# Splitting a two-instruction copy out of PSUM around another ScalarE instruction in a chunked scan

## The chip, the cores and the metric

The kernel runs on 1 core of one Trainium2 chip. The metric is the device time of one execution in microseconds (us), taken as the median over runs; shorter is better. Engines are named as the profile names them: PE is TensorE's matmul, PEld its weight load, DVE is VectorE, ACT is ScalarE ("Scalar" below), POOL is GpSimd, SP is SyncE.

## What is computed

A gated linear recurrence, then a feed-forward network with weights and activations rounded to 4 bits, each with a residual and a layer norm. The change touches the recurrence alone:

```python
u  = gelu(x @ W_u.T + b_u) * sigmoid(x @ W_g.T + b_g)   # x: 32 sequences x 512 steps x 256
uB = einsum('btd,hd->tbh', u, Bm)
def step(s, uB_t):
    s = s @ A.T + uB_t
    y = s @ Cm.T + D
    return (s, y)
x = layernorm(x + ys)                    # ys: the y of all steps
x = layernorm(x + ffn4(x))               # fp4 weights and activations, w_gate, w_up, w_down
```

## The kernel before

The 512 steps of each sequence are cut into 16 chunks of 32 steps, so that one step of the local scan has 32 x 16 = 512 columns. Fp32 values are held as a pair of fp32r tiles, `_hi` (a copy) and `_lo` (value minus copy), and each product is three matmuls, hi x hi, lo x hi and hi x lo, over two halves of the contraction: `passes` (line 344) issues six matmuls of 128x512 for one output half.

`scan_block` runs the local scan in 16 pairs of steps (0 to 15); pair 0 is set up by hand, and `pairs` (line 249) then issues one `body` for pair 1, hardware loops for pairs 2 to 5, 6 to 12 and 13 to 14 (`SEGMENTS`: squaring a power of A and quantising weights; quantising alone; neither), and one body for pair 15. Each engine has its own program, in program order; the engines are tied by semaphores alone. "First half of pair i" below is the work on the even step 2i, "second half" that on step 2i+1.

In pair i, PE runs `project(2i)` (24 matmuls, x to u and gate), `add_b(i-1)` (12 matmuls; `w_ready` rises after each half h), `add_a2(i-1)` (12 matmuls onto the same two banks; half h waits for `w_kept`, that Scalar has copied that bank out), `project(2i+1)` (waits for `x_lo`; in pairs 1 to 5 with the 16 small matmuls of line 381 between its halves, which wait for `s_lo`), `direct(i)` (line 427), `add_ab(i)`, and so on to the next pair's `project`, which waits for `r_ready`. Pair 1 has no `add_a2`: there PE waits for both copies, then for `x_lo`, and goes on to `project(3)`.

In the same stretch Scalar runs `activate(2i)` (gelu and tanh of two halves), `x_split(2i+1)` (line 495: x_hi, 128x1024, a copy of what DVE's transpose put into PSUM), `keep_w(i-1)` (line 519: two copies of 128x512, bank SB+h into w_pair), `keep_s(i-1)` (line 528: s_hi, after `add_a2`), then `activate(2i+1)`. DVE makes x_lo (line 604) from x_hi, then u_hi and u_lo (lines 626, 629), s_lo (line 635), and in pairs 1 to 12 also rounds a piece of the weights (lines 677, 132, 133, 686, 688, 138, 143, 705). In the second half it transposes the next x (line 599), and adds PE's `direct` result to the rows (line 645, two instructions per pair, with the weight rounding's line 138 between them; they give `r_ready`). POOL adds D to one block of rows per pair (line 331), as soon as the rows' DMA lands; SP issues that DMA after the one for the next x, which waits for DVE's transpose of the second half of the pair before (`x_turned`).

The loop body of Scalar:

```python
def body(i, squaring, quantising):
    activate(2 * i)
    x_split(2 * i + 1)
    keep_w(i - 1)
    keep_s(i - 1)
    activate(2 * i + 1, squaring=i if squaring else None)
```

Of the kernel before, what the change touches and what calls it, by code (L numbers as in the profile page):

```python
# [27 lines left out]
HALVES = DIM // P  # L28
# [31 lines left out]
def need(eng, sem, value):  # L60

    if isinstance(value, int) and value <= 0:
        return
    eng.wait_ge(sem, value)
# [10 lines left out]
def one(ap, pattern, **kw):  # L75
    return ap.rearrange(pattern, **kw)
# [79 lines left out]
def scan_block(nc, allocator, sem, bank, w_pair, r_even, ident, Dbc, A2_hi, A2_lo, powT, x_tok, last_state,  # L156
               w_all, x_rows, x_blocks, W_u, b_u, W_g, b_g, A, Bm, Cm, D, w_gate, w_up, w_down):
    with ExitStack() as stack:
# [93 lines left out]
        def pairs(eng, body):  # L252

            body(1, True, True)
            for start, stop, squaring, quantising in SEGMENTS:
                with eng.Fori(start, stop) as i:
                    body(i, squaring, quantising)
            body(LAST, False, False)
# [220 lines left out]
        @block.scalar  # L479
        def _(act):  # L480
            with nc.allow_non_contiguous_dma(reason="a column of a small vector"):
                act.dma_start(bias_u[:, :], b_u.rearrange("(h p) -> p h", p=P)).then_inc(small_loaded, 16)
                act.dma_start(bias_g[:, :], b_g.rearrange("(h p) -> p h", p=P)).then_inc(small_loaded, 16)
            act.dma_start(Dbc[:, :], D.unsqueeze(0).to_broadcast([P, DIM])).then_inc(small_loaded, 16)

            def weight(i, b, turned):
                act.wait_ge(weight_turned, turned)
                act.activation(one(split[i][0][:, :, :], "p h k -> p (h k)"), bank[:, b, :], ACT.Copy,
                               scale=0.5 if i == WB else 1.0).then_inc(weight_hi, 1)

            def x_split(j):
                act.wait_ge(x_turned, j + 1)

                need(act, z_ready, 2 * j)
                act.activation(x_hi[:, :, :], bank[:, XT:XT + HALVES, :], ACT.Copy).then_inc(x_hi_ready, 1)

            def activate(j, squaring=None):
                for h in range(HALVES):
                    if squaring is not None and h == 1:
                        act.wait_ge(squared, squaring)  # L500
                        act.activation(pow_m, bank[:, SQ_M, :].rearrange("p (h k) -> p h k", h=HALVES),
                                       ACT.Copy).then_inc(power_kept, 1)
                    act.wait_ge(z_ready, 2 * j + h + 1)

                    need(act, u_lo_ready, 2 * j - 1 + h)
                    act.activation(u[:, h, :], bank[:, ZU + h, :], ACT.Gelu, bias=bias_u[:, h:h + 1])\  # L506
                        .then_inc(gelu_ready, 1)

                    need(act, u_ready, 2 * j + h)
                    act.activation(gate[:, :], bank[:, ZG + h, :], ACT.Tanh, bias=half_g[:, h:h + 1], scale=0.5)\  # L510
                        .then_inc(gate_ready, 1)

            def keep_w(i):

                for h in range(HALVES):
                    act.wait_ge(w_ready, 2 * i + h + 1)
                    dst = w_pair[:, i, h, :] if isinstance(i, int) else \
                        one(w_pair[:, bass.ds(i, 1), h, :], "p i c -> p (i c)")
                    act.activation(dst, bank[:, SB + h, :], ACT.Copy).then_inc(w_kept, 1)

            def keep_s(i):

                if isinstance(i, int) and i == 0:
                    act.wait_ge(w_ready, 2)
                else:
                    act.wait_ge(s_ready, 2 * i)
                for h in range(HALVES):
                    act.activation(s_hi[:, h, :], bank[:, SB + h, :], ACT.Copy).then_inc(s_hi_ready, 1)

            weight(WU, SB, 1)  # L530
            weight(WG, SB + 1, 2)
            act.wait_ge(small_loaded, 48)
            act.activation(half_g[:, :], bias_g[:, :], ACT.Copy, scale=0.5).then_inc(bias_ready, 1)
            x_split(0)
            act.wait_ge(bias_ready, 1)
            activate(0)
            weight(WB, SB, 3)
            act.wait_ge(weight_turned, 4)
            act.activation(ACT_f[:, :, 0:DIM], bank[:, SB + 1, :].rearrange("p (h k) -> p h k", h=HALVES), ACT.Copy)\
                .then_inc(a_turned_kept, 1)  # L540
            x_split(1)
            activate(1)
            act.wait_ge(weight_turned, 5)
            act.activation(ACT_f[:, :, DIM:2 * DIM], bank[:, SB, :].rearrange("p (h k) -> p h k", h=HALVES), ACT.Copy)\
                .then_inc(c_turned_kept, 1)
            x_split(2)
            act.wait_ge(product_ready, 1)
            act.activation(split[WAB][0][:, :, :], bank[:, SB:SB + 2, 0:DIM], ACT.Copy, scale=0.5).then_inc(weight_hi, 1)
            act.activation(split[WCB][0][:, :, :], bank[:, SB:SB + 2, DIM:2 * DIM], ACT.Copy, scale=0.5)\
                .then_inc(weight_hi, 1)  # L550
            act.wait_ge(product_ready, 2)
            act.activation(A2_hi[:, :, :], bank[:, ZU, :].rearrange("p (h k) -> p h k", h=HALVES), ACT.Copy).then_inc(weight_hi, 1)
            act.wait_ge(product_ready, 3)
            act.activation(pow_m, bank[:, ZG, :].rearrange("p (h k) -> p h k", h=HALVES), ACT.Copy)\
                .then_inc(power_kept, 1)

            def body(i, squaring, quantising):
                activate(2 * i)
                x_split(2 * i + 1)
                keep_w(i - 1)  # L560
                keep_s(i - 1)
                activate(2 * i + 1, squaring=i if squaring else None)
                if not isinstance(i, int) or i < LAST:
                    x_split(2 * i + 2)
                if quantising:
                    act.wait_ge(w_scaled, i)
                    act.activation(w_mag, w_grid, ACT.Abs, scale=ROUND).then_inc(w_mag_ready, 1)
                if isinstance(i, int) and i == LAST:

                    act.wait_ge(w_quantised, PIECES)  # L570

            pairs(act, body)
            keep_w(LAST)
            act.wait_ge(s_ready, 2 * LAST)
            act.activation(last_state, bank[:, SB:SB + HALVES, :], ACT.Copy).then_inc(last_kept, 1)
# [1003 lines left out]
```

## Time and profile before

| | |
|---|---|
| time, median of 3 runs | 1529.06 us (1529.04 to 1529.99) |
| the profiled execution | 1531.1 us, its span 1529.3 us |
| mean granted clock of PE | 0.991 |
| busy over the span: PE, PEld | 1474.5 us (96%), 1290.2 us (84%) |
| busy over the span: DVE, ACT, POOL | 1257.8 us (82%), 925.4 us (61%), 687.7 us (45%) |
| the scan | from the start to about 418 us; pairs 1 to 15 from about 49 us on |
| behind it | a short block that carries states between chunks (418 to 442 us), then the row tiles with the feed-forward part, to the end |

Times in the rows are microseconds from the span's start. In the timeline a matmul's start is what counts: matmuls are pipelined, and in an unbroken run of the 128x512 form they start about 0.233 us apart while each lasts about 0.40 us. A PEld row with idle time in brackets is a weight load that could not begin.

### The profile page before, as it was taken

How to read it: one execution, taken by the hardware profiler on the slowest of the kernel's cores; microseconds unless marked ns; L12 is line 12 of the kernel's file. 1: busy time of each engine (PE TensorE's matmuls, PEld its weight loads, DVE VectorE, ACT ScalarE, POOL GpSimd, SP SyncE). 2: the span in 40 equal slices, each digit the busy share in tenths (PEclk: the TensorE clock that was granted, in tenths of full speed). 3: DMA queues.
4: the chain of work that ended last, by engine and by line, in shares of the span. 5: the costliest groups of instructions: out<-in, count | busy, mean ns of one | idle time of the engine just before them, and what ended most of it. 6: DMA issues, size and time to landing. Idle time of an engine off the chain costs nothing.

```text
span 1529.3 us, 29267 instructions
## 1 busy us (share of the span) xinstructions
PE 1474.5 (96%) x8498; PEld 1290.2 (84%) x8498; DVE 1257.8 (82%) x2817; ACT 925.4 (61%) x2094; POOL 687.7 (45%) x1176
## 2 busy tenths in 40 slices
PE   5999999999978999999999999999999999999997
PEld 4787788787767998998998989889899899889886
DVE  3676877876458899899999999999999999999985
ACT  3343344344235777677677777777766767767765
POOL 0100110110015656656656656556566565665663
PEclk9999999999989999999999999999999999999999
DMA  7222232332100000000000000000000000000000
GB/s 163 56 56 69 55 69 57 81 69 56 35 17 5 25 26 25 25 26 21 27 24 21 27 24 21 27 21 24 27 21 24 24 24 24 23 25 24 26 25 25
DMA packets 108063, 55.07 MB, mean 36 GB/s; under 512 B 71664, under 2 KB 107760, under 8 KB 108016
## 3 DMA queue, kind: packets, MB, share of 16 engines
q1 hardware_dynamic: 107328, 54.35, 13.7%
q8 instruction: 24, 0.39, 0.1%
q10 hardware_dynamic: 688, 0.13, 0.1%
q14 instruction: 23, 0.19, 0.0%
HBM read 37.69 MB, written 16.78 MB: 36 GB/s over the span
## 4 chain that ended last, share of the span: by engine, by line
DVE 29%; POOL 16%; issue 15%; ACT 7%; PE 3%; POOLq 0%; DVEq 0%; ACTq 0%; DMA 0%
DVE h_q L153 7%; POOL h_q L1232 5%; POOL x_grid L1238 4%; DVE xT_lo L1494 3%; DVE x_tok L1497 2%; POOL h_q L1228 2%; POOL x_tok L1253 2%; DVE x_tok L138 2%; DVE x_grid L138 2%; ACT bank L1460 2%; DVE x_first L1488 2%; DVE x_tok L1549 2%; DVE x_tok L1501 2%; ACT r_even L1410 2%; ACT S_hi L1407 1%
## 5 line engine op out<-in xcount | busy, mean ns | idle before, releaser
L1275 PE MATMUL bank<-guT_hi,xT_hi 128*128 128x512 f32 (+1 forms) x768 | 299.3, 390 | 0.0
L1275 PE MATMUL bank<-guT_hi,xT_lo 128*128 128x512 f32 (+1 forms) x768 | 287.7, 375 | 0.0
L1275 PE MATMUL bank<-guT_lo,xT_hi 128*128 128x512 f32 (+1 forms) x768 | 286.6, 373 | 0.0
L1228 POOL TENSOR_TENSOR h_q<-h_q,x_tok 128x64 f32<-128x64 f32 x128 | 37.7, 295 | 368.4 <-DVE h_q L153 368.4
L331 POOL TENSOR_TENSOR r_even<-r_even,Dbc 128x1024 f32 (+1 forms) x16 | 40.3, 2521 | 348.6 <-DMA r_even<-in_L_attn_x_dram 348.6
L1371 PE MATMUL bank<-wdT_hi,hT_hi 128*128 128x256 f32 x640 | 181.1, 283 | 2.2 <-ACT hT_lo L1435 2.0
L1232 POOL TENSOR_TENSOR h_q<-h_q,x_tok 128x704 f32<-128x704 f32 x128 | 178.5, 1395 | 10.0
L1371 PE MATMUL bank<-wdT_hi,hT_lo 128*128 128x256 f32 x640 | 181.3, 283 | 0.0
L1371 PE MATMUL bank<-wdT_lo,hT_hi 128*128 128x256 f32 x640 | 181.1, 283 | 0.0
L1275 PEld LDWEIGHTS bank<-guT_lo,xT_hi 128*128 128x128 f32 x768 | 145.2, 189 | 21.6
L1275 PEld LDWEIGHTS bank<-guT_hi,xT_lo 128*128 128x128 f32 x768 | 144.5, 188 | 22.1
L1275 PEld LDWEIGHTS bank<-guT_hi,xT_hi 128*128 128x128 f32 x768 | 145.2, 189 | 18.1
L506 ACT ACTIVATE u<-bank,bias_u 128x512 f32<-128x512 f32 x64 | 44.2, 690 | 179.8 <-PE bank L344 179.8
L1387 ACT ACTIVATE squares<-r_even,x_tok 128x256 bf16 (+1 forms) x248 | 128.4, 518 | 31.4 <-DVE r_even L1521 16.5
L1402 ACT ACTIVATE hT_hi<-bank 128x256 fp32r<-128x256 f32 x128 | 49.4, 386 | 135.6 <-POOL x_tok L1255 129.7
L1267 PE MATMUL bank<-ident,h_q 128*128 128x128 f32 x768 | 126.4, 274 | 4.5 <-POOL h_q L1232 4.2
L1435 ACT ACTIVATE hT_lo<-bank 128x256 fp32r<-128x256 f32 (+1 forms) x256 | 111.7, 492 | 30.4 <-PE bank L1347 30.4
L1371 PEld LDWEIGHTS bank<-wdT_hi,hT_hi 128*128 128x128 f32 x640 | 121.8, 190 | 3.5 <-ACT hT_lo L1435 3.4
L1371 PEld LDWEIGHTS bank<-wdT_hi,hT_lo 128*128 128x128 f32 x640 | 122.5, 191 | 0.0
L1371 PEld LDWEIGHTS bank<-wdT_lo,hT_hi 128*128 128x128 f32 x640 | 122.0, 191 | 0.0
L1460 ACT ACTIVATE bank<-x_grid 128x256 f32<-128x256 f32 x128 | 49.7, 388 | 114.3 <-POOL x_grid L1238 114.1
L618 DVE SCALAR_TENSOR_TENSOR u<-gate,u 128x512 f32<-128x512 f32 x64 | 45.3, 708 | 80.1 <-ACT gate L510 79.9
(204 smaller groups left out, 4390.8 us busy)
## 6 DMA issues: line engine op xcount, KB each, us to landing
out_dram<-r_even SPq DMA_DIRECT2D x124, 128.0 KB, 1.7
x_tok<-in_L_attn_x_dram SPq DMA_DIRECT2D x116, 128.0 KB, 3.1
r_even<-in_L_attn_x_dram SPq DMA_DIRECT2D x16, 512.0 KB, 4.3
r_even<-in_L_attn_x_dram SPq DMA_DIRECT2D x60, 128.0 KB, 2.1
w_pair<-in_L_attn_x_dram SPq DMA_DIRECT2D x12, 128.0 KB, 5.2
w_all<-in_L_ffn_w_down_dram SPq DMA_DIRECT2D x1, 704.0 KB, 7.2
w_all<-in_L_ffn_w_gate_dram SPq DMA_DIRECT2D x1, 640.0 KB, 5.8
w_all<-in_L_ffn_w_up_dram SPq DMA_DIRECT2D x1, 640.0 KB, 6.1
```

Source lines behind the costliest of these rows:

```text
L138: dve.scalar_tensor_tensor(grid, mag, STEP_MIN, grid, ALU.max, ALU.add).then_inc(ready, 1)
L153: dve.scalar_tensor_tensor(mag, mag, STEP_MIN, grid, ALU.max, ALU.subtract, reverse1=True).then_inc(ready, 1)
L1228: pool.tensor_tensor(blocks16(h_q[:, INNER:KCH * P]), blocks16(h_mag[:, INNER - KLAST:INNER]), spread(h_unit[:, prev.parity, (INNER - KLAS ...
L1232: pool.tensor_tensor(blocks16(h_mag), blocks16(h_mag), spread(h_unit[:, prev.parity, :], P, INNER), ALU.mult).then_inc(h_q_ready, 1)
L1238: pool.tensor_tensor(blocks16(x_grid), blocks16(row(quant)), spread(x_inv, P, DIM), ALU.mult).then_inc(x_scaled, 1)
L1267: return pe.matmul(out, block, ident[:, :], start=first, stop=last, is_transpose=True)
L1275: mm = pe.matmul(flat[:, a:b], x[:, kh, :], w[:, kh, a:b], start=i == 0, stop=i == len(todo) - 1)
L1371: pe.matmul(bank[:, FFN, 0:DIM], a[:, c, :], w[:, c, :], start=c == 0 and i == 0, stop=False)
L1387: act.activation(squares[:, :], x, ACT.Square, bias=sums[:, now, which:which + 1], scale=-float(DIM), accum_out=var[:, now, which:which + ...
L1402: act.activation(hT_hi[:, 4:KCH, :], bank[:, HT_B, 0:2 * P].rearrange("p (c t) -> p c t", t=P), ACT.Copy).then_inc(hT_hi_ready, 1)
L1435: act.activation(part, bank[:, b, 0:part.shape[1]], ACT.Copy).then_inc(hT_lo_ready, 1)
L1460: act.activation(x_mag, x_grid, ACT.Abs, scale=ROUND).then_inc(x_mag_ready, 1)
```

## The change

`keep_w` takes the halves that it is to copy. Scalar's body copies half 0 ahead of `x_split`, and half 1 behind it. No instruction is added or removed apart from register work in the loops; nothing changes on the other engines' programs.

```diff
-            def keep_w(i):
-
-                for h in range(HALVES):
+            def keep_w(i, halves=range(HALVES)):
+
+                for h in halves:
                     act.wait_ge(w_ready, 2 * i + h + 1)
...
             def body(i, squaring, quantising):
                 activate(2 * i)
+                keep_w(i - 1, (0,))
                 x_split(2 * i + 1)
-                keep_w(i - 1)
+                keep_w(i - 1, (1,))
                 keep_s(i - 1)
```

Scalar's program in pair 1, which is written out without a loop (u, gate: `activate`; x_hi: `x_split`; w_pair: `keep_w`; s_hi: `keep_s`), the piece of the difference:

```order
 L506 ACTIVATE u<-bank,bias_u 128x512
 L510 ACTIVATE gate<-bank,half_g 128x512
-L495 ACTIVATE x_hi<-bank 128x1024
-L519 ACTIVATE w_pair<-bank 128x512 x2
+L519 ACTIVATE w_pair<-bank 128x512
+L495 ACTIVATE x_hi<-bank 128x1024
+L519 ACTIVATE w_pair<-bank 128x512
 L528 ACTIVATE s_hi<-bank 128x512 x2
 L506 ACTIVATE u<-bank,bias_u 128x512
```

The first of the two copies moved ahead of x_hi; everything else stands where it stood.

Scalar's program in the body of a loop (pairs 2 to 14), with what each row waits for, before:

```order
L510 ACTIVATE gate<-bank,half_g 128x512 [waits u_ready]
L492 REGISTER_ALU
L64 ISA [waits x_turned]
L495 ACTIVATE x_hi<-bank 128x1024 [waits z_ready]
L516 ISA
L519 ISA [waits w_ready]
L519 ACTIVATE w_pair<-bank 128x512
L516 REGISTER_ALU
L519 ISA [waits w_ready]
L519 ACTIVATE w_pair<-bank 128x512
L528 ACTIVATE s_hi<-bank 128x512 [waits s_ready]
```

and now:

```order
L510 ACTIVATE gate<-bank,half_g 128x512 [waits u_ready]
L516 ISA
L519 ISA [waits w_ready]
L519 ACTIVATE w_pair<-bank 128x512
L492 REGISTER_ALU
L64 ISA [waits x_turned]
L495 ACTIVATE x_hi<-bank 128x1024 [waits z_ready]
L516 REGISTER_ALU
L519 ISA [waits w_ready]
L519 ACTIVATE w_pair<-bank 128x512
L528 ACTIVATE s_hi<-bank 128x512 [waits s_ready]
```

The wait for `w_ready` of half 0 now stands ahead of the wait for `x_turned` and of x_hi.

## Rows read from the trace of the kernel before

**Rows 1.** Waits of PEld, 45 to 420 us: us in total, times, longest.

```profile
PEld bank L344 <- ACT w_pair L519: 9.4, 14, 1.2
```

**Rows 2.** Timeline of pair 7: start us, us, engine, line; [idle before <-releaser].

```profile
208.76 0.40 PE L344 MATMUL bank<-u_hi,wb_lo 128*128 128x512 f32 x1
...
209.31 1.03 ACT L495 ACTIVATE x_hi<-bank 128x1024 fp32r<-128x1024 f32 x1 [0.24 <-DVE bank L599]
...
210.16 0.40 PE L344 MATMUL bank<-u_hi,wb_lo 128*128 128x512 f32 x1
210.23 1.08 ACT L519 ACTIVATE w_pair<-bank 128x512 f32 x2
...
210.87 0.19 PEld L344 LDWEIGHTS bank<-s_hi,A_hi 128*128 128x128 f32 x1 [0.74 <-ACT w_pair L519]
...
211.21 0.39 PE L344 MATMUL bank<-s_lo,A_hi 128*128 128x512 f32 x1
```

**Rows 3.** Timeline of PEld at the same place of pair 15.

```profile
394.62 0.19 PEld L344 LDWEIGHTS bank<-s_hi,A_hi 128*128 128x128 f32 x1 [0.46 <-issue]
```

**Rows 4.** Timeline of pair 2, by engine.

```profile
82.08 1.23 DVE L604 TENSOR_TENSOR x_lo<-bank,x_hi 128x1024 fp32r<-128x1024 f32 x1 [0.15 <-ACT x_hi L495]
82.22 0.40 PE L344 MATMUL bank<-u_hi,wb_lo 128*128 128x512 f32 x1
...
82.75 0.60 ACT L519 ACTIVATE w_pair<-bank 128x512 f32 x1 [0.22 <-PE bank L344]
...
85.49 0.39 PE L344 MATMUL bank<-x_hi,wu_hi 128*128 128x512 f32 x1
...
86.31 1.29 DVE L635 TENSOR_TENSOR s_lo<-bank,s_hi 128x512 fp32r<-128x512 f32 x2 [0.54 <-ACT s_hi L528]
...
88.28 1.89 PE L381 MATMUL bank<-w_pair,powT 128*128 128x256 f32 x8
```

**Rows 5.** Timeline of pair 1, first half and the start of its second.

```profile
55.70 0.40 PE L344 MATMUL bank<-u_hi,wb_lo 128*128 128x512 f32 x1
55.89 1.03 ACT L495 ACTIVATE x_hi<-bank 128x1024 fp32r<-128x1024 f32 x1
56.95 1.22 DVE L604 TENSOR_TENSOR x_lo<-bank,x_hi 128x1024 fp32r<-128x1024 f32 x1 [0.15 <-ACT x_hi L495]
58.27 0.48 PE L344 MATMUL bank<-x_hi,wu_hi 128*128 128x512 f32 x1 [0.78 <-ACT w_pair L519]
60.55 1.28 DVE L635 TENSOR_TENSOR s_lo<-bank,s_hi 128x512 fp32r<-128x512 f32 x2
61.93 1.97 PE L381 MATMUL bank<-w_pair,powT 128*128 128x256 f32 x8 [0.60 <-issue]
62.06 2.48 DVE L688 TENSOR_TENSOR w_pair<-w_all,w_pair 128x352 f32<-128x352 f32 x1
```

**Rows 6.** Timeline of pair 1's end: DVE's rounding, POOL's add, PE's next project.

```profile
72.60 0.52 DVE L138 SCALAR_TENSOR_TENSOR w_pair<-w_pair 128x352 f32<-128x352 f32 x1
73.00 2.40 POOL L331 TENSOR_TENSOR r_even<-r_even,Dbc 128x1024 f32 x1 [8.84 <-DMA r_even<-in_L_attn_x_dram]
73.95 0.49 PE L344 MATMUL bank<-x_hi,wu_hi 128*128 128x512 f32 x1
```

**Rows 7.** Timeline of pair 3's end, the same instructions.

```profile
124.59 2.39 POOL L331 TENSOR_TENSOR r_even<-r_even,Dbc 128x1024 f32 x1 [23.06 <-DMA r_even<-in_L_attn_x_dram]
124.83 2.53 DVE L138 SCALAR_TENSOR_TENSOR w_pair<-w_pair 128x352 f32<-128x352 f32 x1
127.29 0.68 DVE L645 TENSOR_TENSOR r_even<-bank,r_even 128x512 f32 x1
128.19 0.49 PE L344 MATMUL bank<-x_hi,wu_hi 128*128 128x512 f32 x1 [1.70 <-DVE r_even L645]
```

**Rows 8.** Timeline of pair 2's end, DVE and POOL.

```profile
98.70 0.52 DVE L138 SCALAR_TENSOR_TENSOR w_pair<-w_pair 128x352 f32<-128x352 f32 x1
...
99.12 2.40 POOL L331 TENSOR_TENSOR r_even<-r_even,Dbc 128x1024 f32 x1 [23.72 <-DMA r_even<-in_L_attn_x_dram]
```

## The prediction

> **What bounds the kernel now.** PE is busy for 96% of the span, so I read first where it is not: the waits of PEld over the scan. There a weight load waits 14 times for Scalar's copy at line 519, 9.4 us in all, 1.2 at most [rows 1]. The longest is pair 1's, the other 13 are pairs 2 to 14, one each, at the first matmul of `add_a2`. Then the timeline of one pair, to see what this place looks like. In pair 7 the last matmul of `add_b` starts at 210.16, the weights of `add_a2` load at 210.87 after 0.74 us of waiting, and the second matmul starts at 211.21 [rows 2]. Two steps of an unbroken run take 2 x 0.233 = 0.47 us; here they took 1.05, so PE lost 0.58 us, which is the wait less 0.16. The reason stands in the Scalar rows between: Scalar was free from 209.07 (x_hi at 209.31 less the idle 0.24), PE had finished half 0 of the bank at 208.76 + 0.40 = 209.16, yet the copies started only behind x_hi, at 210.23. Between these places PE runs without a break; its other long waits in the scan, for the rows (r_even), matter below. The scan ends before the row tiles begin, so a microsecond won or lost on PE in it is one of the total.
>
> **The gain, pairs 2 to 15.** Thirteen waits are 9.4 - 1.2 = 8.2 us; less 13 x 0.16 that no stall costs, 6.1 us. Pair 15 has the same wait under another name, 0.46 us [rows 3], of which 0.30 counts. Together 6.4 us, if all of it goes. Does it? In the changed order Scalar's copy of half 0 waits for PE. In the loops such a copy starts 0.13 us behind the matmul's end (82.22 + 0.40 to 82.75) [rows 4]. In pair 7 that is 209.29, it ends at 209.89, and PE wants it at 210.16 + 0.23 = 210.39: half a microsecond to spare. The other half is behind x_hi: two copies take 1.08 us for 0.60 each, so the next instruction starts 0.48 behind one, x_hi at 209.77, the second copy 0.92 later (210.23 - 209.31) at 210.69, done at 211.29; PE wants it six matmuls in, at 211.79. No wait is left at either place.
>
> **What it delays.** Queued behind the new wait are x_hi, then x_lo on DVE, then all that DVE does up to s_lo. The worst place is pair 2 (3 to 5 are alike): half 0 ends at 82.22 - 6 x 0.233 + 0.40 = 81.22, the copy starts at 81.35, x_hi at 81.83 instead of 81.02 (x_lo at 82.08 less 0.03 less 1.03), 0.81 us later. x_lo then ends at 84.12; PE wants it at 85.49 - 0.23 = 85.26, so this is covered by `add_a2`. Ahead of s_lo DVE had 0.54 us of idle time [rows 4], so s_lo moves by at most 0.27, to end at 87.87; the products of line 381, which wait for it, want it at 88.28 - 0.23, less 0.10 for the signal, 87.95. Covered by 0.08 us; I cost it at nothing, and at four times the excess if that is wrong, some 0.5 us at most. In pairs 6 to 15 nobody wants s_lo so soon. The register work moved in the loops runs under Scalar's own instructions, nothing. No DMA is moved: SP waits for DVE's transpose, which is not behind x_hi.
>
> **The loss, pair 1.** Here there is no `add_a2`, so an early half 0 helps nobody: PE waits for both copies and for x_lo, and starts at 58.27, 0.10 behind x_lo's end (56.95 + 1.22) [rows 5]. Now the copy waits for half 0 until 55.70 + 0.40 = 56.10, up to 0.13 more; x_hi starts 0.48 behind that, between 56.58 and 56.71, instead of 55.89: 0.7 to 0.8 us later, I take 0.75. x_lo and PE's start move by that. DVE has no idle time ahead of s_lo in this pair [rows 5], so s_lo moves too, and the products at 61.93, which came 0.10 behind its end, with it. Pair 1 is 0.75 us later from there on.
>
> This runs into another engine. DVE's instruction of line 138 takes 0.52 us, but 2.53 where POOL's add began 0.24 us ahead of it: it then ended 0.38 behind POOL's end (127.36 against 126.98), the second r_even started 0.07 ahead of that end, and PE, which waits for r_even, lost 1.70 us [rows 7]. In pair 1 line 138 ran at 72.60, and POOL's add began at 73.00 [rows 6]: it got through. With 0.75 more it comes at 73.35. POOL does not move along: its rows are asked for behind a transpose that stands behind line 688, and this was itself held, 2.48 us, to 64.54 [rows 5]; started at 62.81 it is still held to the same end. So line 138 is held to 75.40 + 0.38 = 75.78, r_even ends at 75.71 + 0.68 = 76.39, and PE starts 0.22 behind it (128.19 against 127.97) at 76.61 instead of 73.95 [rows 6, 7]. Pair 1 costs 2.7 us, the 0.75 among it. Bounds: 0.75 if it is not held, 2.9 if everything takes its longer value.
>
> [...]
>
> **Sum.** -6.4 + 2.7 = -3.7 us. Against the profiled execution's own 1531.1 us (span 1529.3) that is 1527.4; the median of the runs shown lies 2.0 below the profiled one, at 1529.06, so I predict **1525.4 us**. A difference under 0.2% (3.1 us) can't be told from none here.
>
> **The rivals.**
> *Pair 1 is not held.* If POOL's add starts 0.35 us later, or the shift is smaller, line 138 gets through, and pair 1 costs 0.75: -5.6 us, 1523.4. For it: in pair 2 POOL's add began 0.42 us behind line 138 [rows 8], in pair 3 0.24 ahead of it, so this start does scatter. Against: the margin of 0.35 is wider than the 0.24 that sufficed in pair 3 [rows 7]. Chance 0.20. The Trainium skill (Perfetto Trace Analysis, "GPSIMD Engine Instruction") holds the recorded span of a GpSimd instruction to be unreliable, which speaks for this rival; by the trace alone no row decides it.
>
> *One more pair is held.* Pair 2 got through by 0.42 us. Its order of events hangs on the same transpose before and after, so it should stay; should the add come early, PE loses pair 3's 1.70 and some 0.25 at the restart: -1.8 us, 1527.3. Chance 0.15.
>
> *The copy is released late, and the kernel is slower.* If Scalar learnt of half 0 only with the end of `add_b`, x_hi and both copies would queue behind it: in pair 7 the copy would start at 210.16 + 0.40 + 0.13 = 210.69, end at 211.29, and PE start at 211.34 where it now starts at 210.87, 0.47 lost in each of 14 pairs, 6.6 us, and with pair 1's 2.7 the time is 1538.4. It decides from the point where half 0 is told over 0.5 us after its last matmul. Against: in pair 2 the second copy follows its matmul by 0.13 [rows 4]. Chance 0.05.
>
> *It does nothing for PE.* If the stall stood for something else, say the wait for s_lo that stands in the same place, only pair 1's loss is left: 1531.8. Against: in pair 7 the load starts 0.04 us behind the first copy's end, 210.23 + 0.60 [rows 2]. Chance 0.05.
>
> The forecast has the remaining 0.55.
>
> **How the numbers follow.** The forecast's own spread is the 0.5 us of the uncertain terms and the 1 us by which the shown runs differ, 1524.5 to 1526.2. The range takes in the first two rivals with the same spread: 1522.8 to 1528.2. Faster by over 0.2% is below 1526.0: most of the forecast (0.43) and nearly all of the first rival (0.19), 0.62. Within 0.2%: the rest of the forecast, the second rival and the last, 0.33. Slower: 0.05.
>
> **What would show it.** Right: no PEld wait for line 519 at `add_a2` from pair 2 on; x_hi in the loops 0.4 to 0.8 us later against PE; the project of pair 1's second half 0.75 later; line 138 of pair 1 over 2 us long, and a wait of PE for r_even of about 1.9 us behind it that was not there. Wrong: PEld waits that stay, a wait of line 381 for s_lo in pairs 2 to 5, line 138 of pair 1 at 0.52 us, or another pair's at 2.5.

## The result and the profile after

The changed kernel takes 1521.98 us (median of 7 runs, 1518.66 to 1526.33) against 1529.06 (7 runs, 1527.62 to 1531.83): ratio 0.9954, interval 0.9939 to 0.9970, which is 4.6 to 9.3 us less. The forecast was 3.7 us less, so the sign was right and the size was not; a second measurement, below, gave 0.9971 (0.9956 to 0.9986), 2.1 to 6.7 us less. The profiled execution has a span of 1521.5 us, 7.8 less than before.

The waits of PEld over the scan, changed kernel (us in total, times, longest):

```profile
PEld bank L344 <- issue: 2.5, 2, 2.1
PEld bank L344 <- DVE u_lo L630: 2.5, 1, 2.5
PEld bank L344 <- ACT w_pair L519: 1.9, 1, 1.9
```

Of the 14 waits for line 519 [rows 1] one is left, pair 1's, and it grew from 1.2 to 1.9 us. Pair 7's timeline, the place of [rows 2]:

```profile
205.52 0.40 PE L344 MATMUL bank<-u_hi,wb_lo 128*128 128x512 f32 x1
...
206.05 0.60 ACT L519 ACTIVATE w_pair<-bank 128x512 f32 x1 [0.22 <-PE bank L344]
...
206.54 1.02 ACT L495 ACTIVATE x_hi<-bank 128x1024 fp32r<-128x1024 f32 x1
...
206.92 0.40 PE L344 MATMUL bank<-u_hi,wb_lo 128*128 128x512 f32 x1
...
207.16 0.39 PE L344 MATMUL bank<-s_hi,A_hi 128*128 128x512 f32 x1
...
207.39 0.39 PE L344 MATMUL bank<-s_lo,A_hi 128*128 128x512 f32 x1
...
207.45 0.60 ACT L519 ACTIVATE w_pair<-bank 128x512 f32 x1
207.60 1.23 DVE L605 TENSOR_TENSOR x_lo<-bank,x_hi 128x1024 fp32r<-128x1024 f32 x1 [0.98 <-ACT x_hi L495]
```

The copy of half 0 starts 0.13 us behind the end of the matmul that it waits for (205.52 + 0.40), x_hi 0.49 behind the copy's start, and PE's matmuls go on in steps of 0.23 through the place where 0.58 us was lost. DVE now waits 0.98 us for x_hi instead of 0.50; nobody waits for that. Pair 1, the place of [rows 5]:

```profile
55.48 0.60 ACT L519 ACTIVATE w_pair<-bank 128x512 f32<-128x512 f32 x1
55.97 1.02 ACT L495 ACTIVATE x_hi<-bank 128x1024 fp32r<-128x1024 f32 x1
...
57.02 1.23 DVE L605 TENSOR_TENSOR x_lo<-bank,x_hi 128x1024 fp32r<-128x1024 f32 x1 [0.89 <-ACT x_hi L495]
...
58.35 0.47 PE L344 MATMUL bank<-x_hi,wu_hi 128*128 128x512 f32 x1 [1.51 <-ACT w_pair L519]
```

PE starts 1.91 us behind the last matmul of `add_b` (56.44) where it was 1.17: the shift that was forecast. At the pair's end, the place of [rows 6]:

```profile
72.67 0.52 DVE L138 SCALAR_TENSOR_TENSOR w_pair<-w_pair 128x352 f32<-128x352 f32 x1
...
73.10 0.68 DVE L646 TENSOR_TENSOR r_even<-bank,r_even 128x512 f32<-128x512 f32 x1
73.29 2.40 POOL L331 TENSOR_TENSOR r_even<-r_even,Dbc 128x1024 f32 x1 [9.82 <-DMA r_even<-in_L_attn_x_dram]
...
74.11 0.49 PE L344 MATMUL bank<-x_hi,wu_hi 128*128 128x512 f32 x1
```

Line 138 takes 0.52 us: it was not held. POOL's add came 0.6 us behind it. That POOL's add came later, too, is taken up under "Why the prediction was wrong". And in pair 3, where line 138 was held before [rows 7], it now got through as well:

```profile
124.52 0.52 DVE L138 SCALAR_TENSOR_TENSOR w_pair<-w_pair 128x352 f32<-128x352 f32 x1
...
125.18 2.41 POOL L331 TENSOR_TENSOR r_even<-r_even,Dbc 128x1024 f32 x1 [23.20 <-DMA r_even<-in_L_attn_x_dram]
```

To separate these effects, the table gives the time from one even step's first project matmul to the next one's for each pair, read from PE's timeline as the difference of the two starts (for pair 1 of the kernel before, 73.95 - 48.83). "End" is from `add_b`'s first matmul behind pair 15 to the scan's last matmul. The kernels named are explained below.

| kernel | pair 1 | 2 | 3 | 4 | 5 | 7 | 14 | 15 | end | sum |
|---|---|---|---|---|---|---|---|---|---|---|
| before | 25.12 | 26.25 | 27.99 | 28.04 | 22.75 | 23.02 | 23.21 | 24.95 | 5.47 | 367.63 |
| changed | 25.93 | 26.01 | 25.89 | 27.74 | 22.55 | 22.43 | 22.43 | 24.65 | 5.47 | 360.18 |
| after_again | 25.86 | 25.99 | 27.78 | 28.09 | 22.54 | 22.44 | 22.43 | 24.65 | 5.47 | 362.27 |
| pair1_old | 25.12 | 25.99 | 25.88 | 27.93 | 22.54 | 22.44 | 22.43 | 24.65 | 5.49 | 359.49 |
| pair1_only | 25.94 | 26.23 | 26.13 | 28.00 | 22.76 | 23.03 | 22.65 | 24.96 | 7.02 | 367.44 |
| both_ahead | 31.38 | 27.29 | 28.48 | 28.63 | 23.04 | 22.97 | 22.94 | 24.97 | 7.04 | 377.30 |
| rows_first_old | 25.09 | 26.13 | 26.12 | 26.13 | 22.65 | 23.00 | 22.65 | 24.96 | 7.04 | 364.12 |
| rows_first | 25.80 | 25.91 | 25.88 | 25.93 | 22.42 | 22.43 | 22.42 | 24.65 | 7.03 | 359.46 |
| rows_first_pair1 | 25.08 | 25.90 | 25.90 | 25.90 | 22.43 | 22.42 | 22.43 | 24.64 | 5.47 | 357.16 |
| short_add_old | 25.12 | 26.24 | 26.11 | 26.13 | 22.64 | 22.68 | 22.64 | 24.95 | 5.47 | 360.59 |
| short_add | 25.86 | 26.00 | 25.90 | 25.90 | 22.43 | 22.44 | 22.43 | 24.65 | 7.02 | 359.68 |
| held_pair1 | 27.69 | 25.99 | 27.76 | 27.86 | 22.54 | 22.43 | 22.43 | 24.65 | 5.47 | 363.93 |
| held_pair1_old | 27.03 | 27.76 | 27.97 | 28.03 | 22.76 | 23.02 | 22.65 | 25.06 | 7.02 | 371.89 |

Of the 7.45 us between the first two sums, pair 3's hold is 1.9 (27.99 against 26.12 where it is not held), pair 1 costs 0.81, and the other 14 pairs give 6.4 (pair 3 counted as 26.12 - 25.89): the change alone is -5.6 us. The last 0.65 us of the 8.1 by which PE reached the scan's end sooner (408.36 for 416.46) were there before pair 1 began.

### The profile page after: what moved, and what is told of

Its sections match the earlier page's. It is cut to its first block, busy times and chain, and to the rows that moved or that the text cites. A ratio compares the mean times of both kernels' runs of the same rounds, so it can differ in the third digit from the quotient of the medians.

```text
span 1521.5 us, 29267 instructions
## 1 busy us (share of the span) xinstructions
PE 1470.5 (97%) x8498; PEld 1291.2 (85%) x8498; DVE 1256.1 (83%) x2817; ACT 925.1 (61%) x2094; POOL 687.5 (45%) x1176
## 4 chain that ended last, share of the span: by engine, by line
DVE 29%; POOL 16%; issue 15%; ACT 8%; PE 3%; POOLq 1%; DVEq 0%; ACTq 0%; DMA 0%
DVE h_q L153 7%; POOL h_q L1233 5%; POOL x_grid L1239 4%; DVE xT_lo L1495 3%; DVE x_tok L1498 2%; POOL h_q L1229 2%; POOL x_tok L1254 2%; DVE x_tok L138 2%; DVE x_grid L138 2%; ACT bank L1461 2%; DVE x_first L1489 2%; DVE x_tok L1550 2%; DVE x_tok L1502 2%; ACT r_even L1411 2%; ACT S_hi L1408 1%
```

## The experiments

Edits are shown against the changed kernel; a name that ends in `_old` is the same edit in the kernel before.

**Once more, and pair 1 by itself.** These three, and both_ahead below, were timed together on one chip. after_again is the changed kernel unedited. pair1_old keeps the old order in pair 1, pair1_only has the new one there alone:

```diff
-                keep_w(i - 1, (0,))
+                early = (0,) if not isinstance(i, int) or i > 1 else ()
+                keep_w(i - 1, early)
                 x_split(2 * i + 1)
-                keep_w(i - 1, (1,))
+                keep_w(i - 1, tuple(h for h in range(HALVES) if h not in early))
```

(in pair1_only the condition is `isinstance(i, int) and i == 1`). Expected:

> The changed kernel once more, as the measure for the other three. Theory A (the change is worth -6.4 us at add_a2 and +0.75 us in pair 1, and what is beyond that is how often DVE's line 138 happens to be held by POOL's add, some 1.9 us each time, in pairs 1 to 4): about -5.6 us against before on average, single runs in steps of some 2 us around it. Theory B (the change itself moves POOL's adds behind line 138, so that fewer are held): -7 to -9 us again, with the same scatter. In the profile, by both, no PEld wait for line 519 at add_a2 from pair 2 on.

> The change without its part in pair 1, which keeps x_hi ahead of both copies. Theory A: 0.75 us faster than the changed kernel, -6.4 us against before apart from the holds; PE starts pair 1's second project 1.17 us after the last matmul of add_b, as before, not 1.91. The rival, that pair 1's order costs nothing because DVE is the limit there anyway: the same time as the changed kernel, and the products of line 381 at the same distance from the start of pair 1.

> The change in pair 1 alone. Theory A: +0.75 us against before, up to +2.7 where line 138 of pair 1 is held behind it; the stalls of pairs 2 to 15 stay, 8.2 us of PEld waits for line 519 besides pair 1's. The forecast as it stood, that the hold follows from the shift: +2.7 us. Theory B: faster than before, by the holds that the change is said to move.

Measured: after_again 1524.33 us, ratio 0.9971 (0.9956 to 0.9986), which is -4.4 us; pair1_old 1522.77, 0.9968 (0.9956 to 0.9980); pair1_only 1529.80, 1.0007 (0.9991 to 1.0022). The times don't part them, since single runs of each lie up to 10 us apart; the table does. Pair 1 takes 25.12 in the old order and 25.86 to 25.94 in the new, whatever the other pairs do: 0.75 to 0.82 us lost. after_again has the waits for r_even in pairs 3 and 4 that the kernel before had; with the same holds, it is 5.4 us shorter over the scan. In pairs 3 and 4 nothing here speaks for theory B: line 138 of pair 3 got through in pair1_only, whose loops have the old order, as in the changed kernel, and pair 4's was held in all of these. In pair 1 the change does move POOL's add, which is shown further down.

**Both copies ahead of x_hi.**

```diff
-                keep_w(i - 1, (0,))
+                keep_w(i - 1)
                 x_split(2 * i + 1)
-                keep_w(i - 1, (1,))
```

> Both copies ahead of x_hi. x_hi then waits for the end of add_b: in the rows of before, pair 2's second copy at 82.75, x_hi at 83.23, x_lo done at 85.5 where PE wants it at 85.26, and s_lo 1.3 us late for the products of line 381. Theory A (x_hi has just over 1 us to give in the loops, and s_lo nearly nothing in pairs 2 to 5): no wait for line 519, but PE waits for x_lo in each pair (0.3 to 0.4 us) and for s_lo in pairs 2 to 5 (1 us), pair 1 some 2 us later; about 10 us slower than the changed kernel, some 4 us slower than before. The rival, that x_hi's delay is covered whatever it is: as fast as the changed kernel.

Measured: 1541.14 us, 1.0082 (1.0063 to 1.0100), 17 us above after_again. PE's waits, from 45 to 420 us:

```profile
PE bank L344 <- DVE r_even L645: 4.9, 4, 1.8
PE bank L344 <- DVE x_lo L604: 3.0, 13, 0.2
PE bank L381 <- issue: 2.9, 4, 1.2
```

The waits for x_lo and the later start of line 381's products are as expected in kind: 0.5 us a pair from pair 6 on (22.97 against 22.44), 1.3 in pair 2. The sum was too small because pair 1 lost 5.5 us, not 2: its x_hi came 1.4 later; then DVE's second u_lo (line 629) ran under POOL's first add of this pair and took 2.85 us instead of 0.68, so that s_lo and the products of line 381, which wait for it, came another 2.2 later; and then line 138 was held, too, as it was in pairs 3 and 4, 1.9. So x_hi has about the room that the prediction gave it, and splitting the copy is what keeps within it.

**Line 138 behind the second r_even.** In the same body of DVE:

```diff
-                if quantising:
-                    dve.wait_ge(w_mag_ready, i)
-                    round_up(dve, w_grid, w_mag, w_rounded)
                 keep_r(i, 1)
+                if quantising:
+                    dve.wait_ge(w_mag_ready, i)
+                    round_up(dve, w_grid, w_mag, w_rounded)
```

in the kernel before, in the changed kernel, and in the changed kernel with pair 1 in the old order (best_again is this last one, run a second time).

> The kernel before, with DVE's line 138 behind the second r_even, so that PE's wait for r_even never stands behind a held line 138. Theory A (the scatter and pairs 3 and 4's waits of 1.7 us are holds of line 138 by POOL's add): 2 to 4 us faster than before, runs closer together, no wait of PE for r_even over 0.3 us in pairs 1 to 4, whatever POOL does. The rival, that r_even is late for another reason, PE's direct: as before.

> The changed kernel with DVE's line 138 behind the second r_even. Against the run above, where holds cost nothing either, this is the change alone. Theory A: -6.4 + 0.75 = -5.6 us against it, and some -8 to -10 against before. Theory B (part of the measured -7 is fewer holds): the same -5.6 here; a difference of 7 or more would say that the gain at add_a2 was sized too small.

> The same, with pair 1 in the old order. Theory A: 0.75 us faster than the run above, 6.4 us faster than the first of this call, the fastest of all. The rival, that pair 1's order is free: the same as the run above.

> The changed kernel with pair 1 in the old order and line 138 behind the second r_even, once more: 6.4 us from the order on Scalar, 2 to 4 from the holds, 8.5 to 10.5 us faster than before, some 1519 to 1520 us, runs within 3 us of each other. The rival, that the first run of it was a lucky one: no faster than the changed kernel, 1522 to 1524 us.

Measured: rows_first_old 1526.62, 0.9976 (0.9966 to 0.9986); rows_first 1521.48, 0.9939 (0.9926 to 0.9952); rows_first_pair1 1519.61, 0.9930 (0.9917 to 0.9942), and again 1520.61, 0.9925 (0.9904 to 0.9947). In all of them PE waits nowhere for r_even in pairs 1 to 4 (the table's 26.1 and 25.9), though line 138 is held in two or three of these pairs, as it was in two before. Between the first two lies the change without any wait for a held line 138: -5.1 us in the medians, -4.65 in the sums, of which pair 1 is +0.71 and pairs 2 to 15 -5.4 (fewer holds of line 143, so smaller stalls to remove, see below). The third is the fastest kernel of the study.

**POOL's add cut short.** To take the hold itself away, POOL adds D to 16 columns of one row block only; the rest of D is left out.

```diff
-                pool.tensor_tensor(rows, rows, Dbc[:, :].unsqueeze(1).to_broadcast([P, GROUPS, DIM]),
+                part = rows[:, 0:1, 0:16]
+                pool.tensor_tensor(part, part, Dbc[:, 0:16].unsqueeze(1).to_broadcast([P, 1, 16]),
                                    ALU.add).then_inc(x_plus_d, 1)
```

> The kernel before, with POOL's add of D cut to 16 columns of one row block in each pair (the rest of D is left out), so that it can hold nothing for long. Theory A: no DVE instruction of lines 138, 143, 688 or 705 over 1 us, no wait of PE for r_even in pairs 3 and 4; 2 to 4 us faster than before, as fast as the kernel with line 138 behind r_even. The rival, that something other than POOL's add stretches them (the DMA of the rows): they stay at 2.5 us, and so does the time.

> The changed kernel with POOL's add of D cut to 16 columns of one row block in each pair (the rest of D is left out), beside the kernel before with the same cut, which took 25.1, 26.2, 26.1, 26.1, then 22.66 us per pair. Theory A2 (of the 0.58 us lost in pairs 6 to 14, 0.23 stands for the order on Scalar and some 0.35 for POOL's hold on DVE's line 143, which made the transpose and so x_hi late): pairs 2 to 15 0.23 us shorter each, pair 1 0.75 longer; about 2.5 us faster than that kernel, not 5.6, so some 1521 us. The rival, that the change is worth 0.58 a pair with or without POOL's add: 5 us faster, 22.1 us per pair.

Measured: short_add_old 1523.68, 0.9959 (0.9946 to 0.9972); short_add 1523.33, 0.9943 (0.9922 to 0.9964). They were timed on different chips, and short_add's profile carries the slower end of 7.02, so the medians don't show the change; short_add's time missed what was expected. Without the column "end" the sums differ by 2.46 us (355.12 and 352.66): pair 1 is 0.74 longer and pairs 2 to 15 some 0.23 shorter each. No DVE instruction of the scan is stretched in either. PEld's wait in short_add_old, beside [rows 1]:

```profile
PEld bank L345 <- ACT w_pair L520: 6.3, 14, 1.2
```

The old order loses only 0.22 us a pair without POOL's add (22.66 against 22.44), not 0.58. The rest of the stall in pairs 6 to 14 was POOL's doing. The traces with POOL's whole add say the same: with the old order in the loops, a pair from 6 to 13 takes 22.96 to 23.03 us where line 143 is held (2.7 us) and 22.83 to 22.85 where line 705 is held instead (2.6 us); in the new order it takes 22.43 to 22.51 either way. DVE's rows of the kernel before, pair 7, from line 143 (2.74 us; 0.51 when it is not held) to the transpose that x_hi reads:

```profile
204.07 2.74 DVE L143 SCALAR_TENSOR_TENSOR w_pair<-w_pair 128x352 f32<-128x352 f32 x1
206.85 0.52 DVE L705 TENSOR_TENSOR w_all<-w_pair 128x352 f32 x1
207.32 0.69 DVE L618 SCALAR_TENSOR_TENSOR u<-gate,u 128x512 f32<-128x512 f32 x1
207.93 1.25 DVE L599 STREAM_TRANSPOSE bank<-x_tok 128x1024 f32<-128x1024 f32 x1
```

x_hi then waited 0.24 us for that transpose [rows 2], with the copies behind it in Scalar's queue. With half 0 ahead, PE no longer hangs on either.

**A hold in pair 1, by force.** POOL's add there was made to wait for the end of x_lo (hold_pair1, hold_pair1_old):

```diff
-            for i in range(2):
+            for i in range(3):
+                if i == 2:
+                    pool.wait_ge(x_lo_ready, 5)
                 plus_d(i, r_even[:, i, :, :])
-            with pool.Fori(2, PAIRS) as i:
+            with pool.Fori(3, PAIRS) as i:
```

> The changed kernel, in which POOL's add in pair 1 waits for x_lo of the next step, so that it begins some 0.5 us ahead of DVE's line 138 there. The forecast's price for a held line 138 (1.9 us on PE): pair 1 takes 27.6 to 27.9 us from project to project where it took 25.93, line 138 takes over 2 us, and PE waits for r_even some 1.5 to 2 us. The rival, that the hold in pair 1 costs nothing because DVE has time to give there: 25.9.

> The kernel before with the same wait of POOL in pair 1. If the price is the hold's and not the change's: pair 1 takes 26.9 to 27.1 us where it took 25.12, and the rest is as before. If the hold needs the change's shift to matter: 25.1.

This missed: POOL's add was still waiting for its rows and began at 73.98, behind line 138 (73.45); pair 1 took 25.93 and 25.21 us, the times 1524.28 and 1530.89. So in a second pair of kernels SP also asks for these rows ahead of the next x:

```diff
-            with sp.Fori(2, LAST) as i:
+            sp.wait_ge(x_plus_d, 2)
+            load_rows(2)
+            sp.wait_ge(x_turned, 5)
+            load_squares(5, 1, squares())
+            sp.wait_ge(x_turned, 6)
+            load_squares(6, 0, squares())
+            with sp.Fori(3, LAST) as i:
                 load_pair(i)
```

> The changed kernel with pair 1's rows asked for ahead of the next x, so that they have landed, and POOL's add there released by the end of x_lo, some 0.4 us ahead of line 138. The forecast's price: line 138 over 2 us, a wait of PE for r_even, and 27.5 to 27.8 us for pair 1 instead of 25.93. The rival, that the hold costs nothing in pair 1: 25.9.

> The kernel before with the same two edits. If the price is the hold's own: pair 1 takes 26.7 to 27.1 us instead of 25.12, so that the change costs 0.75 us in this pair with the hold as without it. If the hold needs the change's shift: 25.1.

The timeline of held_pair1 at the end of pair 1:

```profile
72.99 2.39 POOL L337 TENSOR_TENSOR r_even<-r_even,Dbc 128x1024 f32<-128x1024 f32 x1 [8.90 <-DVE x_lo L613]
73.42 2.34 DVE L138 SCALAR_TENSOR_TENSOR w_pair<-w_pair 128x352 f32<-128x352 f32 x1
...
75.68 0.68 DVE L654 TENSOR_TENSOR r_even<-bank,r_even 128x512 f32<-128x512 f32 x1
...
76.60 0.49 PE L352 MATMUL bank<-x_hi,wu_hi 128*128 128x512 f32 x1 [1.72 <-DVE r_even L654]
```

Pair 1 takes 27.69 us, 1.76 more than unheld, and 27.03 in the old order, 1.91 more. Line 138 ends 0.38 behind POOL. The times are 1525.55, 0.9966 (0.9954 to 0.9978), and 1534.04, 1.0020 (1.0005 to 1.0035).

## Why the prediction was wrong

- **The gain, 6.4 us in pairs 2 to 15**: right, 6.4 in the table. Its reason was half told. That the copies stood behind x_hi is shown; that in pairs 6 to 14 some 0.35 of the 0.58 us came from POOL's hold on line 143 (705 in pair 10, 618 in pair 14), through the transpose, was not seen, though the 0.24 in [rows 2] named the transpose.
- **What it delays**: right for x_lo and s_lo, which are covered in pairs 2 to 15; both_ahead shows where the cover ends. "No DMA is moved" did not hold in pair 1, see below.
- **Pair 1's shift, 0.75 us**: right, 0.74 to 0.82.
- **The held line 138 in pair 1, 1.9 us**: the step that failed, by its condition and not its price. Forced, the hold costs 1.76 us. Unforced it did not come about in any of four traces of the new order with line 138 in its place. The prediction's reason was "POOL does not move along", and that is what was wrong. Line 138 starts 6.3 to 6.4 us behind the end of the transpose that sets off POOL's rows in the old order and 7.0 to 7.2 in the new, as forecast. But POOL's add moved, too, by nearly as much as line 138, because SP asked for its rows later. Before and after:

```profile
66.49 1.93 SPq L277 DMA_DIRECT2D x_tok<-in_L_attn_x_dram  x4
68.64 0.42 SPq L271 DMA_DIRECT2D r_even<-in_L_attn_x_dram  x1
```

```profile
65.80 3.03 SPq L277 DMA_DIRECT2D x_tok<-in_L_attn_x_dram  x4
69.05 0.42 SPq L271 DMA_DIRECT2D r_even<-in_L_attn_x_dram  x1
```

 The four loads ahead of the rows took 1.93 us to issue before and 3.03 after. All of the difference is in the second of them, 0.35 us before and 1.45 after. In both traces the DMA queue that carries the engines' instructions moves one packet of 16 KB in this stretch (from 64 to 69.5 us, before and after; 1.1% of 16 engines' 5.5 us is 1.0 us, 1.5% is 1.3):

```profile
q8 instruction: 1, 0.02, 1.1%
q8 instruction: 1, 0.02, 1.5%
```

 Eleven traces have SP's loads and POOL's whole add as in the kernel before (both_ahead, where the packet came behind these issues, is left out). In all eleven SP's second issue ended 0.39 to 0.41 us behind the end of this packet. The packet starts 0.30 to 0.35 us (once 0.54) behind the start of Scalar's copy at line 501, which follows the products of line 381, and so it moves with the shift of pair 1. By the order that each trace has in pair 1, in us:

| order in pair 1 | traces | packet starts, from the pair's start | SP's second issue takes | rows asked for, behind the transpose's end | POOL's add starts, behind it | line 138 in its place starts, behind it |
|---|---|---|---|---|---|---|
| old | 6 | 17.14 to 17.18 | 0.35 to 0.98 | 2.32 to 2.95 | 6.68 to 8.00 | 6.28 to 6.44 |
| new | 5 | 17.87 to 18.11 | 1.05 to 1.45 | 3.04 to 3.42 | 7.49 to 8.36 | 6.96 to 7.16 |

 In the new order the rows are asked for 0.65 us later on average, and POOL's add starts 0.60 later. That the packet holds SP's issue up is read from these traces; no edit tested it. The rest is scatter: from SP's request to POOL's add it is 4.24 to 5.14 us. The prediction took its margin of 0.35 us from one trace, whose 6.68 is the smallest of the eleven. An estimate from the table: with the starts of the old order, POOL's add would have been ahead of a line 138 at 6.96 to 7.16 in two traces of six (6.68, 6.93), about level with it in two (7.09, 7.14) and behind it in two, so the hold would have been an even chance; with the start moved along it came in none. The prediction called this "Pair 1 is not held", named a later start of POOL's add as its condition, and gave it 0.20.
- **The rest of the miss.** Without that hold the forecast would have been -5.6 us, the rival's 1523.4, 1.4 above the median measured first. Both measured intervals hold -5.6. That the first profile lay lower goes with pair 3, which was held before and not after. With line 138 in its place and both_ahead left out, pair 3 was held in three of four traces with the old order in the loops (not in pair1_only) and in two of five with the new (after_again, held_pair1; not in the changed kernel, pair1_old, hold_pair1). Whether the change also makes such a hold rarer there is not settled; more profiles of each order would be needed.
- **The other rivals**: "the copy is released late" is out, 0.13 us in every pair of the loops and 0.04 in pair 1; "it does nothing" is out; "one more pair is held" was not seen in pair 2 of any kernel with line 138 in its old place.

On the hold the Trainium skill (SBUF — State Buffer, "Who interferes with whom") says that a VectorE instruction with two SBUF inputs contends with a GpSimd one that reads SBUF, and one with a single SBUF input outside the faster modes does not. The traces agree: line 138, with both inputs in SBUF, is held, while r_even, with PSUM as its other input, ran its usual 0.68 us from 124.31 in rows_first under POOL's add from 124.18. A held line 138 ended 0.38 to 0.39 us behind POOL's recorded end in each of 30 holds in pairs 1 to 4, which is less than the 0.52 us that it takes by itself.

## What to carry to other kernels

In an engine's queue, a short copy that another engine waits for goes ahead of a long one that has a microsecond to give; but count, for each stage of the loop, which of the two is wanted first: where nobody waits for the short one, as in pair 1, the swap is a plain loss (0.75 us), and a condition on one pair gets it back. A collision that depends on when a DMA lands must be priced by the scatter of its start, over several pairs or runs, and not by the margin in one trace; and the start itself must be followed back through the issuing queue, since a change on another engine can move it. Better than pricing it is to take the critical instruction out from behind the one that can be held: line 138 behind r_even was worth 3.4 us in the kernel before, and together with the new order everywhere but in pair 1 10 to 11.

## What the runs showed of the hardware

After a wait of about 2 us on PE, the granted clock sometimes fell and sometimes not, in kernels that are alike there. Behind pair 15 PE idles 2.05 to 2.06 us for u_lo in all sixteen profiles; the last 24 matmuls of the scan then took 5.46 to 5.49 us in nine of them and 7.01 to 7.04 in the other seven. The stretches of rows_first (columns: us; busy us of PE, PEld, DVE, ACT, POOL; granted clock; DMA):

```profile
400.00:402.00 2.00, 1.37 (x6) 1.14 (x7) 0.58 (x1) 0.00 (x0) 0.00 (x0) 0.98 0.00 0
402.00:404.00 2.00, 2.00 (x7) 1.52 (x5) 0.00 (x0) 0.60 (x1) 0.00 (x0) 0.50 0.00 0
404.00:406.00 2.00, 2.00 (x7) 1.59 (x6) 0.00 (x0) 0.60 (x1) 0.00 (x0) 0.66 0.03 8
406.00:408.00 2.00, 2.00 (x9) 1.32 (x7) 0.00 (x0) 0.00 (x0) 0.00 (x0) 1.00 0.00 0
```

and of the changed kernel at the same place:

```profile
402.00:404.00 2.00, 1.11 (x5) 0.92 (x6) 0.83 (x2) 0.00 (x0) 0.00 (x0) 1.00 0.00 0
404.00:406.00 2.00, 2.00 (x10) 1.63 (x9) 0.00 (x0) 0.60 (x2) 0.00 (x0) 1.00 0.00 0
```

0.50 is the lower of the clock's two levels, 1.2 of 2.4 GHz; it cost 1.55 us. The same happened in held_pair1_old behind pair 1's wait of 1.79 us (pair 2 took 27.76 us, granted clock 0.50 from 76 to 79 us) and not in held_pair1 behind one of 1.72. This, the hold in pair 3 and the time at which pair 1 begins (47.1 to 49.0 us over the profiles) are candidates for the scatter between runs of one kernel; with one profile per run of a kernel, how much of it they make is not shown.
